# Three middle visits instead of two in each half of the last row pair, and other visits held back

**Profiler page.** How to read it: one execution, slowest core, us unless ns; L and a number is a source line. 1 busy time by engine, 2 the same in 40 slices (tenths; PEclk the granted TensorE clock), 3 DMA queues, 4 the chain that set the end, 5 groups by cost and what they waited for, 6 DMA issues and landing times.

```text
span 1637.1 us, 17354 instructions
## 1 busy us (share of the span) xinstructions
PE 1570.5 (96%) x5984; PEld 1100.0 (67%) x5984; DVE 1174.5 (72%) x1353; ACT 756.0 (46%) x1170; POOL 1308.1 (80%) x648
## 2 busy tenths in 40 slices
PE   2989899999999999999999999999999999999997
PEld 1656667777777777777777777767767777676664
DVE  4878788787676666666576768676765776888875
ACT  4665555454444443434353435344433433456656
POOL 5999989888787777767587779687776787799997
PEclk9999999999999999999999999999999999999998
DMA  9999999999999999999999999999999999999994
GB/s 285 311 332 288 298 307 309 294 290 284 266 262 265 249 236 250 226 236 214 237 250 275 305 255 307 253 304 256 264 275 258 257 277 269 297 330 346 329 324 127
DMA packets 443255, 450.10 MB, mean 275 GB/s; under 512 B 17184, under 2 KB 437280, under 8 KB 443168
## 3 DMA queue, kind: packets, MB, share of 16 engines
q1 hardware_dynamic: 218144, 213.02, 51.6%
q10 hardware_dynamic: 215552, 211.84, 50.9%
q0 software_dynamic: 9472, 24.13, 4.9%
HBM read 438.44 MB, written 10.49 MB: 274 GB/s over the span
## 4 chain that ended last, share of the span: by engine, by line
PE 74%; POOL 9%; DMA 9%; DVE 4%; ACT 2%; issue 1%; SPq 1%; POOLq 0%; ACTq 0%; DVEq 0%
PE acc L889 34%; PE acc L880 21%; PE acc L901 17%; POOL low L728 7%; DMA adj_in<-in_adj_dram 5%; DMA x_raw<-in_x_dram 3%; DVE turned L427 2%; POOL out_dram L780 2%; ACT x_raw L559 1%; PE nat L934 1%; DMA b_sb<-in_L_gnn_b_dram 1%; SPq L365 1%; ACT high L579 0%; DVE x_sum L408 0%; PE nat L910 0%
## 5 line engine op out<-in xcount | busy, mean ns | idle before, releaser
L728 POOL TENSOR_TENSOR low<-turned,high 128x1024 fp32r<-128x1024 f32 (+1 forms) x400 | 1172.5, 2951 | 296.1 <-ACT high L579 294.1
L427 DVE STREAM_TRANSPOSE turned<-adj_in 128x1536 f32<-128x1536 f32 (+1 forms) x400 | 814.8, 2037 | 357.3 <-PE acc L901 299.2
L579 ACT CAST high<-turned 128x1024 fp32r<-128x1024 f32 (+1 forms) x400 | 505.8, 1265 | 825.4 <-PE acc L889 520.8
L889 PE MATMUL acc<-high,x_split 128*128 128x512 f32 x1728 | 598.7, 461 | 9.8 <-ACT high L579 9.8
L889 PEld LDWEIGHTS acc<-high,x_split 128*128 128x128 f32 x1728 | 326.5, 190 | 205.4 <-issue 116.9
L889 PE MATMUL acc<-high,y_split 128*128 128x512 f32 x1344 | 429.6, 428 | 0.0
L880 PE MATMUL acc<-turned,x_full 128*128 128x512 f32 x576 | 297.0, 597 | 31.9 <-DMA b_sb<-in_L_gnn_b_dram 29.1
L889 PEld LDWEIGHTS acc<-high,y_split 128*128 128x128 f32 x1344 | 253.0, 188 | 103.4 <-issue 48.6
L901 PE MATMUL acc<-low,x_split 128*128 128x512 f32 x864 | 283.4, 394 | 7.4 <-POOL low L728 7.3
L880 PE MATMUL acc<-turned,y_full 128*128 128x512 f32 x448 | 229.4, 594 | 0.0
L901 PE MATMUL acc<-low,y_split 128*128 128x512 f32 x672 | 226.9, 392 | 2.6 <-POOL low L728 2.5
(11 more groups left out here) (70 smaller groups left out, 474.3 us busy)
## 6 DMA issues: line engine op xcount, KB each, us to landing
adj_in<-in_adj_dram SPq DMA_DIRECT2D x400, 512.0 KB, 9.3
adj_in<-in_adj_dram ACTq DMA_DIRECT2D x400, 512.0 KB, 11.6
part_scratch<-normed POOLq DMA_DIRECT2D x19, 256.0 KB, 7.2
resid<-in_x_dram POOLq DMA_DIRECT2D x64, 64.0 KB, 6.8
h_in<-in_L_gnn_h_dram POOLq DMA_DIRECT2D x64, 64.0 KB, 7.0
part_in<-part_scratch POOLq DMA_DIRECT2D x16, 256.0 KB, 6.7
out_dram<-normed POOLq DMA_DIRECT2D x48, 64.0 KB, 5.6
x_raw<-in_x_dram SPq DMA_DIRECT2D x16, 128.0 KB, 11.1
```

The source lines that it names most:

```text
L427: nc.vector.transpose(turned[t][:, 0:m, :].rearrange("p s (g r) -> p s g r", r=QUAD), view[:, k * BATCH:k * BATCH + m, :, :]).then_inc(tur ...
L579: nc.scalar.copy(high[:, n % HIGHS, parts, :], turned[t][:, 1:1 + parts.stop, :]).then_inc(high_ready, 1)
L728: nc.gpsimd.tensor_tensor(low[t][:, 1:1 + parts.stop, :], turned[t][:, 1:1 + parts.stop, :], high[:, n % HIGHS, parts, :].bitcast(F32), AL ...
L889: last = nc.tensor.matmul(to, split[:, k * SPLITS + s, u, :], high[:, n % HIGHS, s, :], start=False, stop=False)
```

**Timings so far.**

| | before |
|---|---|
| median of 3 runs | 1632.15 us |
| the profiled execution's own time | 1638.88 us |
| span of its profile | 1637.1 us |
| TensorE matmul busy | 1570.5 us (96%) |
| GpSimd busy | 1308.1 us (80%) |
| VectorE busy | 1174.5 us (72%) |
| ScalarE busy | 756.0 us (46%) |
| HBM read, written | 438.44 MB, 10.49 MB |

**Computes.**

```python
x1 = layernorm(x + 0.9 * (adj @ x) + 0.1 * h)
fc = x1 @ W + b
d = adj.sum(axis=1)
dinv = 1 / (sqrt(d) + 1e-8)
out = layernorm(x1 + (adj * dinv[:, None] * dinv[None, :]) @ fc)
```

**Modification.** Row pair 4 gets a middle visit over its chunks 4 to 6 in each half of row pair 7. Its last visits then have one step each (chunk 7) instead of four. The visits that are held open are those of row pairs 5 and 6 instead of 4 and 5, with six steps ahead of chunk 7 instead of ten; between their ends come the last visits of row pairs 4 and 0 in turn. Last visits then have 26 steps, and there are 200 steps as before.

```diff
-MIDDLE = {6: (0, 1), 7: (2, 3)}
+MIDDLE = {6: (0, 1), 7: (2, 3, 4)}
...
-    held = [last(r, half) for r in (chunks - 4, chunks - 3) for half in range(2)]
+    held = [last(r, half) for r in (chunks - 3, chunks - 2) for half in range(2)]
     for visit in held:
         steps += visit[:-1]
-    for visit, (r, half) in zip(held, ((chunks - 2, 0), (chunks - 2, 1), (0, 0), (0, 1))):
+    for visit, (r, half) in zip(held, ((chunks - 4, 0), (0, 0), (chunks - 4, 1), (0, 1))):
         steps += visit[-1:] + last(r, half)
     for r, half in ((2, 0), (2, 1), (1, 0), (3, 0), (3, 1), (chunks - 1, 0), (chunks - 1, 1), (1, 1)):
         steps += last(r, half)
```

**Outcome.** The kernel needs nearly the same time, 0.36% more.

| | before | after |
|---|---|---|
| median of 12 runs | 1632.36 us | 1638.07 us |
| lowest to highest | 1629.49 to 1635.58 us | 1632.55 to 1644.58 us |
| ratio, 95% interval | | 1.0036 (1.0024 to 1.0049) |
| the profiled execution's own time | 1638.88 us | 1638.73 us |
| span of its profile | 1637.1 us | 1636.9 us |

The change makes the kernel 0.36% slower: about 5.9 us by the ratio, 5.7 us between the medians. The two profiled spans are the same only because the profiled execution of before was 6.5 us above its median; that difference lies ahead of row pair 7, as the first comparison shows.

The account below looks back on a forecast made before the run. TensorE was taken to bound row pair 7 and the held steps, GpSimd the stretch where last visits end and stores begin. Moved work gaining almost nothing plus added waits summed to +4 us: 1636 us, between 1629 and 1642.

Parts of the forecast that it names:

- the moved work gains nothing: Row pair 7 against tail: 12 batches add 35.4 us of TensorE and save about 36 us, nothing gained beyond half a microsecond.
- The rival: Tail: the 12 batches cost its mean, 3.42 us each; 5.6 us gained, 1626.5 us; faster by over 0.2%: chance 0.2.
- TensorE stops at the reused bank: First last visit of row pair 0: bank taken at four batches, read at six; 4 us stop, half hidden behind GpSimd.
- the earlier need of y's newest chunk: Chunk needed 12 batches after the first visits' end, not 20; TensorE waits 0 to 2 us for its low part.
- the last visits which end two batches after two others crowd: Three more visits end two batches after two others, so their evacuations crowd: 1 to 2 us.
- the sign: Whole kernel: slightly slower; slower by over 0.2% was given chance 0.44, within 0.2% 0.36.
- +4 us: Whole kernel: the sum of the forecast's gains and added waits, giving 1636 us.

**Why the prediction was right, and which of its terms were not.**

The forecast was 1636 us, about 4 us slower: nothing gained by the moved work, and waits added. Measured were 1638.07 us against 1632.36 us.

The main cause of the loss is one wait. Held visits are last visits that stay open, each on a PSUM bank, until y's newest chunk is there. Between their ends the changed order lets the first last visit of row pair 0 start four batches after the visit whose PSUM bank it takes has ended, and the bank is read for the last time only by VectorE's shift, six batches after the end. TensorE stood for 3.0 us, and the batch behind the stop took 5.89 instead of 2.95 us at a granted clock of 0.50: 5.9 us of TensorE's time, and 5.9 us (ratio 1.0036) is what the kernel lost. With the two visits between the held ones swapped and all else of the change kept, the ratio was 1.0002 (0.9991 to 1.0014). With the kernel before in an order that asks for a bank as early, and nothing else changed, it was 1.0039 (1.0023 to 1.0054), with a wait of 4.85 us for the same step.

Point by point:

- That the moved work gains nothing: right. Twelve batches (a step is 512 rows by 1024 columns and has two) went from the tail, the stretch behind the last first visit, to row pair 7, where they added 35.4 us (279.5 to 314.9 us), just the 12 x 2.95 us that was forecast. With the change and the two visits swapped the tail is 194.9 us, against 229.1 us before: it gave 34.2 us back. The rival, that the tail pays its mean of 3.42 us for each batch and 5.6 us are gained, would have given back 41.0 us. That mean has the stores and the end of the kernel in it, and those stayed. (Its 219 us for the 64 batches were too few: in the trace of before TensorE works on them from 1398.44 to 1627.64 us, 229.2 us or 3.58 us each. With that the rival's gain would have been 7.6 us, still farther from what was measured.)
- That TensorE stops at the reused bank: right, and named before it was seen. The size was off. The stop was put at 4 us, with half of it hidden behind GpSimd, so 2 us. The wait was 3.0 us, shorter than estimated, because VectorE runs ahead of TensorE and only one batch's transposes and two small steps stood between the stop and the shift. But the half-clock batch behind it, 2.9 us more, was left out. And little was hidden: GpSimd needs ScalarE's high part, which needs TensorE's progress, and it stood idle for 4.43 us at this stop; from 1480 to 1520 us it was idle for 6.8 us ahead of its subtractions, against 1.3 us with the two visits swapped. The step that failed is the half that was taken off: an engine that sets the pace hides another's stop only as far as the work queued ahead of it reaches, which here was one batch (it worked on from 1491.88 to 1495.30 us, and then waited).
- That the earlier need of y's newest chunk costs 0 to 2 us: it cost nothing. VectorE had finished y's low part at 1468.9 us, and TensorE's first matmul that needs it came at 1470.2 us with no wait.
- That the last visits which end two batches after two others crowd, at 1 to 2 us: not seen. On GpSimd, which sets the pace there, the chain has the same two pauses before (2.79 and 2.19 us) and after (2.79 and 2.18 us), and the swapped order, with one more such visit, lost nothing clear of the noise (ratio 1.0002).

So the sign and the cause were forecast, but that +4 us came so close to the measured 5.9 us is in part luck: the stop was too small by about 4 us, and two other terms, of 0 to 2 and of 1 to 2 us, did not come.

What stays open: with the first visit's statistics taken earlier, which also removes the stop, the ratio was 1.0016 (0.9997 to 1.0034). The tail of that run is 1.8 us longer than without any loss, and GpSimd's idle 2.27 us, brought in by that edit, is of this size; it was not tested by itself. The two runs that settle the cause change the order of visits; the one that keeps the order lies between. And the wait and the slow clock were not separated by a run: their shares are read from one trace.

**What to carry to other kernels.**

When the order of work on a ring of buffers is changed, list for each buffer the distance between the last reader's place in the program and the next writer's: here one distance that was too short (four batches, where the reader came at six), among the eleven banks that a last visit takes over from another, explains the result. A short stop of TensorE is to be priced with the batch behind it at the clock that the rows show after such a stop, which doubled it here, though not every stop of this length was followed by the lower clock (see below). And work moved between two stretches that are both paced at the same time for each batch gained nothing here, whatever the mean of either stretch.

**What the runs showed of the hardware.**

In the run with the last visits' mean and variance moved to SBUF a VectorE step on 128x4 elements, which takes 0.16 us with one operand in PSUM, took up to 5.7 us with both in SBUF while GpSimd subtracted tiles that lie in SBUF; the first of these ended within 0.03 us of GpSimd's instruction (1495.09 and 1495.06 us). The same shows in both kernels of the study, in a step of the same size that the change does not touch, in the chain behind the last first visit. In the changed kernel's timeline:

```profile
1444.33 9.28 POOL L728 TENSOR_TENSOR low<-turned,high 128x1536 fp32r<-128x1536 f32 x3
...
1448.35 5.29 DVE L463 TENSOR_TENSOR scale<-rstd,deg_root 128x4 f32<-128x4 f32 x1
1453.67 0.16 DVE L465 SCALAR_TENSOR_TENSOR shift<-side,scale 128x4 f32<-128x4 f32 x1
```

The step on two SBUF tiles ends at 1453.64 us, GpSimd's instructions at 1453.61 us; the next, with one operand in PSUM, takes 0.16 us. The Trainium skill, SBUF — State Buffer, section "Who interferes with whom", says that a VectorE instruction with two SBUF inputs contends with a GpSimd instruction that reads SBUF, and that the port pair which both use is an exclusive lock; these rows agree. The step outlasted one GpSimd instruction: it began in the second of the three (1447.80 to 1450.15 us) and ended with the third.

This step has a price in both kernels that no run here took away. TensorE waits behind it for the normalised rows (matmuls of line 928): 3.06 us in the changed kernel and 2.65 us before, and each time its next matmuls ran at a granted clock of 0.50. That is as long a stop as the one that the change brought in.

TensorE's granted clock was 1.00 in the held stretch, and in the changed kernel 0.50 for the 6 us that followed the idle 3.0 us, then 0.98 to 1.00 again. The Trainium skill, TensorE: Matmul & The Clock Gate, section "What's actually happening", describes a clock that is low by default and that activity releases; the rows agree with it as far as they go. The fall does not follow from the length of a stop alone. Of the eight stops of over 2.5 us behind the last first visit in the six traces, six (2.65 to 4.85 us) were followed by matmuls at 0.50. Two were followed by a clock of 1.00: one of 2.74 us, in the kernel before with the other order, and one of 3.25 us, in the kernel with the statistics in SBUF.
